# The first microseconds of a two-layer decoder: who loads the first query weights, when each x tile is turned, and what keeps TensorE busy before

## The diff under test

ScalarE's queue now issues the two loads of the first query weights, ahead of its first copy, in place of SyncE. VectorE takes the variance of tile 0 and normalises it before it waits for tile 1; tile 1 is normalised after the low part of the first half of the query weights. TensorE turns tile 0, projects the queries of unit 0, turns tile 1, and then projects keys and values. ScalarE splits each half of the weights ahead of copying the turned tile. The blank matmuls are four instead of six, and small matmuls of the identity with itself (128 columns) stand behind the wait for the identity (one) and between the first turn and the first projection (two).

```diff
--- before.py
+++ after.py
@@ -195,13 +195,14 @@
         ins.then_inc(self.dve_step, 1)
         return self.dve_steps
 
-    def norm_input(self, dve):
-
-        for b in range(B):
-            dve.wait_ge(self.x_loaded[b], 16)
-            self.variance_of_sum(dve, b, self.x[:, b, :])
-        for b in range(B):
-            self.normalise(dve, 0, b, self.x[:, b, :])
+    def input_variance(self, dve, b):
+
+        dve.wait_ge(self.x_loaded[b], 16)
+        self.variance_of_sum(dve, b, self.x[:, b, :])
+
+    def norm_input(self, dve, b):
+
+        self.normalise(dve, 0, b, self.x[:, b, :])
 
     def norm_added(self, dve, k, tile_sum, ready, between):
 
@@ -542,7 +543,7 @@
                            ACT.Copy).then_inc(self.kept, 1)
 
 
-WARM_BEFORE_X = 6
+WARM_BEFORE_X = 4
 
 
 def attention0(core, ctx, ring, ahead):
@@ -634,8 +635,6 @@
         for b in range(B):
             sp.dma_start(x[:, b, :], dram["x"][b]).then_inc(core.x_loaded[b], 16)
         sp.dma_start(ident[:, :], dram["ident"]).then_inc(core.ident_loaded, 16)
-        for c in range(DC):
-            sp.dma_start(w_raw[:, 0, c, 0:GQ], w_in[0, :, c, 0:GQ]).then_inc(first_q_loaded[c], 16)
         sp.dma_start(w_raw[:, 0, :, GQ:GC], w_in[0, :, :, GQ:GC]).then_inc(first_kv_loaded, 16)
         sp.dma_start(rope[:, :, :], dram["rope"].rearrange("s (a d) -> s a d", a=4)).then_inc(core.rope_loaded, 16)
         sp.dma_start(mask[:, :], dram["mask"]).then_inc(core.mask_loaded, 16)
@@ -748,9 +747,14 @@
         pe.wait_ge(core.blank_set, 1)
         core.warm_clock(pe, ps_t, WARM_BEFORE_X)
         pe.wait_ge(core.ident_loaded, 16)
-        for b in range(B):
+        core.keep_clock(pe, ps_t, 1)
+
+        def turn_input(b):
             core.norm_turned(pe, 0, b, lambda c: ps_s[b][:, c * P:(c + 1) * P]).then_inc(xt_done, 1)
-        project(0)
+
+        turn_input(0)
+        core.keep_clock(pe, ps_t, 2)
+        project(0, between=lambda: turn_input(1))
         project(1)
         turn_qk(0)
         core.keep_clock(pe, bank[7], 4)
@@ -846,9 +850,12 @@
             wait_from(act, wo_done, turn_free(m))
             copy_hi(act, oT_h[turn(m)][:, :], ps_o(m)[:, :]).then_inc(ot_hi, 1)
 
-        for b in range(B):
-            x_hi(b)
-            split_first_q(b)
+        for c in range(DC):
+            act.dma_start(w_raw[:, 0, c, 0:GQ], w_in[0, :, c, 0:GQ]).then_inc(first_q_loaded[c], 16)
+        split_first_q(0)
+        x_hi(0)
+        split_first_q(1)
+        x_hi(1)
         split_first_kv()
         split_q(1)
         copy_qk(0)
@@ -1033,10 +1040,14 @@
             dve.wait_ge(ot_hi, m + 1)
             sub_lo(dve, oT_l[turn(m)][:, :], ps_o(m)[:, :], oT_h[turn(m)][:, :]).then_inc(ot_lo, 1)
 
-        core.norm_input(dve)
-        for b in range(B):
-            x_lo(b)
-            split_first_q(b)
+        core.input_variance(dve, 0)
+        core.norm_input(dve, 0)
+        core.input_variance(dve, 1)
+        x_lo(0)
+        split_first_q(0)
+        core.norm_input(dve, 1)
+        split_first_q(1)
+        x_lo(1)
         split_first_kv()
         dve.wait_ge(core.rope_loaded, 16)
         dve.wait_ge(first_q_done, 1)
```

## What the kernel has to compute

```python
def _layernorm(x, axis=-1, eps=1e-05):
    m = jnp.mean(x, axis=axis, keepdims=True)
    v = jnp.var(x, axis=axis, keepdims=True)
    return (x - m) / jnp.sqrt(v + eps)
...
        q = (x @ Wq).reshape(B, S, N_HEADS, HEAD_DIM).transpose(0, 2, 1, 3)
        k = (x @ Wk).reshape(B, S, N_KV_HEADS, HEAD_DIM).transpose(0, 2, 1, 3)
        v = (x @ Wv).reshape(B, S, N_KV_HEADS, HEAD_DIM).transpose(0, 2, 1, 3)
...
    x = x + _L0_attn_ref(_layernorm(x, axis=-1), L0_attn_Wq, L0_attn_Wk, L0_attn_Wv, L0_attn_Wo)
```

## Where the time went without the edit

| what | value |
|---|---|
| time, median of 3 runs | 212.65 us |
| the profiled execution's own time | 212.53 us |
| its span on the slowest core (core 7) | 210.7 us |
| spans of cores 0 to 7 | 209.4, 209.6, 210.2, 209.3, 209.7, 209.6, 209.9, 210.7 us |
| mean granted TensorE clock, core 7, other cores | 0.992, 0.999 to 1.000 |
| share of the chain that ended last: PE, DVE, POOL, DMA | 75%, 10%, 7%, 2% |
| x tiles, core 7: issue to landing | 2.1 and 4.1 us |
| identity, core 7: issued at, issue to landing | 1.65 us, 3.9 us |
| first query, key and value weights, core 7: median issue to landing | 5.3 us |

### Its profile

How to read it: one execution, slowest core, us unless ns; L and a number is a source line. 1 busy time by engine, 2 the same in 40 slices (tenths; PEclk the granted TensorE clock), 3 DMA queues, 4 the chain that set the end, 5 groups by cost and what they waited for, 6 DMA issues and landing times.

```text
span 210.7 us, 4507 instructions; the slowest of 8 cores (209.3 to 210.7 us)
## 1 busy us (share of the span) xinstructions
PE 199.4 (95%) x1487; PEld 184.2 (87%) x1487; DVE 153.7 (73%) x397; ACT 129.8 (62%) x323; POOL 143.6 (68%) x164
## 2 busy tenths in 40 slices
PE   7799989999999999999999999999996999999994
PEld 6497679999888898898999999998795789999993
DVE  1786987966657399664989999995486767488744
ACT  2446877778897730557667776678653459565640
POOL 3107799798795799895979787766642663677641
PEclk9789999999999999999999999999999999999999
DMA  5992469909900699802999999463440005000001
GB/s 89 279 312 78 144 233 215 329 18 299 325 28 2 167 194 219 308 26 37 177 316 327 310 267 314 160 162 140 149 149 0 3 0 149 5 2 3 2 0 50
DMA packets 15047, 31.54 MB, mean 150 GB/s; under 512 B 2304, under 2 KB 7728, under 8 KB 14896
## 3 DMA queue, kind: packets, MB, share of 16 engines
q1 hardware_dynamic: 15024, 31.25, 50.3%
HBM read 30.94 MB, written 0.30 MB: 148 GB/s over the span
## 4 chain that ended last, share of the span: by engine, by line
PE 75%; DVE 10%; POOL 7%; issue 2%; ACT 2%; DMA 2%; DVEq 0%; SPq 0%; POOLq 0%; ACTq 0%
PE bank L122 17%; PE bank L124 16%; PE bank L123 16%; POOL c_pairs L1171 4%; PE bank L677 2%; PE bank L674 2%; PE bank L675 2%; DMA x<-in_x 2%; PE bank L384 2%; PE bank L1722 2%; DVE a_rc L992 2%; DVE a_rs L993 2%; PE bank L386 1%; PE bank L385 1%; PE bank L1927 1%
## 5 line engine op out<-in xcount | busy, mean ns | idle before, releaser
L138 POOL TENSOR_TENSOR f_h_l<-f_h,f_h_h 128x256 fp32r<-128x256 f32 x39 | 32.6, 836 | 24.2 <-ACT f_h_h L134 24.2
L122 PE MATMUL bank<-f_xT_h,in_h 128*128 128x256 f32 (+1 forms) x164 | 46.3, 283 | 0.0
L124 PE MATMUL bank<-f_xT_h,in_l 128*128 128x256 f32 (+1 forms) x164 | 46.1, 281 | 0.0
L123 PE MATMUL bank<-f_xT_l,in_h 128*128 128x256 f32 (+1 forms) x164 | 46.0, 281 | 0.0
L138 POOL TENSOR_TENSOR in_l<-in_raw,in_h 128x512 fp32r<-128x512 f32 x26 | 34.6, 1331 | 2.5 <-ACT in_h L134 1.6
L134 ACT ACTIVATE in_h<-in_raw 128x1024 fp32r<-128x1024 f32 x21 | 22.2, 1058 | 16.4 <-PE bank L124 16.3
L122 PEld LDWEIGHTS bank<-f_xT_h,in_h 128*128 128x128 f32 (+1 forms) x164 | 30.8, 188 | 0.0
L123 PEld LDWEIGHTS bank<-f_xT_l,in_h 128*128 128x128 f32 (+1 forms) x164 | 30.8, 188 | 0.0
L124 PEld LDWEIGHTS bank<-f_xT_h,in_l 128*128 128x128 f32 (+1 forms) x164 | 30.7, 187 | 0.0
L122 PE MATMUL bank<-out_h,f_h_h 128*128 128x256 f32 (+1 forms) x82 | 23.9, 292 | 0.8 <-issue 0.4
L138 DVE TENSOR_TENSOR out_l<-out_raw,out_h 128x512 fp32r<-128x512 f32 x16 | 24.1, 1508 | 0.2
(11 more groups left out here) (232 smaller groups left out, 576.4 us busy)
## 6 DMA issues: line engine op xcount, KB each, us to landing
in_raw<-in_L_in SPq DMA_DIRECT2D x21, 512.0 KB, 6.4
out_raw<-in_L_out SPq DMA_DIRECT2D x21, 256.0 KB, 6.7
a_w_raw<-in_L_attn_in SPq DMA_DIRECT2D x3, 768.0 KB, 6.6
a_wo_raw<-in_L_attn_out SPq DMA_DIRECT2D x4, 512.0 KB, 5.2
taps_sb<-in_taps SPq DMA_DIRECT2D x1, 2048.0 KB, 11.7
f_spread<-weight_rows SPq DMA_DIRECT2D x4, 512.0 KB, 11.1
taps_sb<-delayed SPq DMA_DIRECT2D x1, 1408.0 KB, 13.3
a_w_raw<-in_L_attn_in SPq DMA_DIRECT2D x3, 256.0 KB, 5.3
```

The costliest lines, as they stand in the source:

```text
L122: pe.matmul(out, lh, rh, start=start, stop=False, **more)
L123: pe.matmul(out, lh, rl, start=False, stop=False, **more)
L124: return pe.matmul(out, ll, rh, start=False, stop=stop, **more)
L138: return eng.tensor_tensor(dst, src, hi.bitcast(F32), ALU.subtract)
```

## Expected

Only the first 8 to 10 us, set by loads and short hand-overs, could move; the later chain is nearly all compute. 212.65 - 0.7 (every core) - 0.3 (core 7's clock) = 211.65, predicted as 211.7 us, range 210.8 to 213.0.

## On the chip

New time over old: 1.0187, so slower.

The changed kernel takes 217.12 us (median of 6 runs, 215.21 to 218.37) where the kernel before takes 212.67 us beside it. The ratio is 1.0187, 95% interval 1.0156 to 1.0218: it is slower by 1.9%, outside the range that was given and on the other side of no change. Ratios are formed from undisturbed runs alone and medians from all, so the two differ a little (4.0 and 4.5 us here).

What follows compares the result with a forecast made beforehand.

Steps and rivals of the forecast that it cites:

- The gain of 0.6 to 0.7 us on every core: Start of the kernel: earlier first turn of tile 0 and earlier weights, less 0.4 us, leave 0.6 to 0.7 us.
- 1.0 us by which TensorE would turn tile 0 earlier: Start, read on core 7: tile 0 normalised from about 4.5 us, first turn done near 6.0 instead of 7.05.
- the weights would land about 1 us sooner: First projection, core 0: query weights issued beside x instead of behind it should land about 1 us sooner.
- the 0.4 us taken back for contention: Start: 0.4 us deducted for weights sharing queues with tile 1 and the identity, and for VectorE's serial splitting.
- four blanks would end near 4.3 us and stop holding TensorE: TensorE's start: at 0.78 us each, four blank matmuls end near 4.3 us instead of 5.8, no longer holding it.
- saving 0.3 us by sparing core 7 its slow stretch: Core 7, 0.52 of full clock for 3.30 us: 0.3 us counted for half a chance of avoiding it.
- The strongest way to a loss that the forecast named: First projection: TensorE idles longer, several cores run at 1.2 GHz, losing 1.6 us against 0.7 gained: 213.5 us.
- what the first projection gains or loses lasts to the end: After the first projection: whatever it gains should last, since the later chain is nearly all compute.

## Looking back

### Why the prediction was wrong

The forecast was 211.7 us, a gain of 1.0; measured were 217.12 us, a loss of 4.5 by the medians and 4.0 by the ratio of 1.0187.

The main cause is the new order of the work, made worse by the slow clock that its waits bring on. With only the order changed, loads and blank matmuls left as they were, the kernel takes 216.63 us against 212.58, ratio 1.0176, nearly the whole loss. It works in two steps:

- Waiting. TensorE turns tile 1 behind the queries of unit 0, and ScalarE and VectorE, which go through their lists in order, hold the splitting of the key and value weights and the rotation of the queries behind copying that tile. At full clock the low part of the second group's weights starts 8.57 us after the first projection, on every core, instead of 6.99 in the median and 6.82 at best. ScalarE also takes the weights ahead of copying tile 0, which costs when they land late: with only the order changed, the first projection started 1.46 us after the first copy of weights instead of 0.77, on every core. In the kernel with only the order changed, the cores that kept their clock ended 1.9 us above the median span of before.
- The clock. TensorE, which now stands longer, ran 43 of 96 early matmuls of 512 columns at 0.63 us and more instead of 0.39 to 0.5 (6 of 96 before). The slowest core got about half the clock for 10.5 us. In the kernel with only the order changed, a core that had been busy 0.18 of 2.20 us got 0.52 of the clock for 7.1 us and ended 2.7 us behind one that kept it.

In the changed kernel itself the parts can be estimated from the one with eight blank matmuls, whose clock was full: of its 3.2 us, about 1.6 are the waits behind the first projection and 1.3 the later start of that projection, as x and the identity land late. The 0.8 us by which the changed kernel is slower still is the clock.

Point by point:

- The gain of 0.6 to 0.7 us on every core, from turning tile 0 earlier and having the weights earlier, is the term that failed, and its sign with it. Its first part, 1.0 us by which TensorE would turn tile 0 earlier, was read from core 7, where VectorE waited for tile 1 until 5.35 us and normalised tile 0 at 6.10. On the other seven cores tile 1's variance started at 3.54 to 4.41 us and tile 0 was normalised at 4.37 to 5.16, so there was little to gain: with the loads put back in the changed kernel TensorE began to turn tile 0 at 5.79 us in the median, against 5.80 before. And the forecast followed tile 0 alone: earlier normalised, earlier turned. The path does not end there. The list was checked for what moves ahead, not for what now stands behind tile 1. With the key and value weights split ahead of tile 1's copies the changed kernel took 215.43 us, 1.7 us less by the medians (1.0 by the ratios), and TensorE's wait of 0.99 us ahead of the keys was gone.
- That the weights would land about 1 us sooner was right in kind and too small: their first copy began at 4.56 us in the median instead of 7.19. But the 0.4 us taken back for contention was far too little. Tile 0 landed at 4.2 us instead of 2.9, the identity was 5.55 us under way instead of 3.35 (medians), and tile 0 was turned 1.8 us later instead of 1.0 earlier. With only the loads moved, the kernel took 215.27 us (ratio 1.0119). The Trainium skill states the rule behind it in "DMA: Bandwidth & Descriptors", section "Issuing engines are not separate DMA queues": transfers started by ScalarE, SyncE or GpSimd run on the same 16 DMA engines and interleave. The traces agree, for x and the identity arrived later once ScalarE's loads ran beside them.
- That four blanks would end near 4.3 us and stop holding TensorE: they ended at 4.5 to 4.9 us, since the first blanks take longer than the mean of six, but there was nothing for TensorE to do until the identity came at 6.0 to 7.6 us. Each blank leaves two records. On four of the eight cores all eight records of the four blanks took 0.63 us or more, and on four the shortest took 0.38 to 0.52; of the twelve records of six blanks the shortest took 0.38 on six cores, and of the sixteen of eight blanks on all eight. So on half the cores four blanks ended before the faster pace had set in. In "TensorE: Matmul & The Clock Gate", section "What's actually happening", the Trainium skill says that "the default state is throttled, and activity releases the throttle"; by that rule the traces agree, for every core began its blanks at 0.63 us a record or more and reached 0.38, where it did, only further on.
- Half a chance was given to saving 0.3 us by sparing core 7 its slow stretch. Core 7 got a granted clock of 0.999 in the mean (under which some of its matmuls were slow all the same), but other cores fell instead. The strongest way to a loss that the forecast named was this clock: longer idle time, several cores at 1.2 GHz in the first projection, 213.5 us. It was right in kind and too small; alone, the four blanks with the small matmuls cost 0.6 us (213.44, ratio 1.0029), and it grew only together with the longer waits. With eight blanks the changed kernel had no slow matmul and took 215.79 us, 1.3 us less by the medians (0.8 by the ratios).
- That what the first projection gains or loses lasts to the end held. The slowest core was 4.8 us late with the second group's weights and 4.8 us late at its end.

The parts do not add up: alone they cost about 2.5 (loads), 3.7 (order) and 0.6 us (blanks) by their ratios, together 4.0. Putting the loads back in the changed kernel gave nothing (217.18 us): ScalarE then waits for the weights with tile 0 turned behind it, and five of eight cores still lost their clock. The changed kernel with only the order put back was not run, so how much the order costs beside the moved loads is known only from its parts. What is left when the key and value weights are split first and the blanks are eight was not tried.

### What to carry to other kernels

When a step is moved later in one engine's list, follow what stands behind its result in every other engine's list: here tile 1's turn held back weight splits that did not need it at all. Issue first what the first step needs, and do not start large loads from a second engine beside a small one that everything waits for. Before counting a gain on every core, look at the row on more than the slowest one. A count of blank matmuls fits one arrival time of the real work, and is too small when a change moves the arrival: here eight kept every matmul fast where four left 43 of 96 slow.

### What the runs showed of the hardware that was not expected

The granted clock does not always tell TensorE's pace. On core 7 of the changed kernel it reads 1.00 throughout this stretch (columns: us, busy of each engine, PEclk, DMA share, GB/s), and in the timeline the matmuls in it are as slow as those at 0.50:

```profile
8.30:10.60 2.30, 2.27 (x6) 1.84 (x7) 1.45 (x3) 0.00 (x0) 0.00 (x0) 1.00 0.94 260
```

```profile
9.32 0.63 PE L676 MATMUL bank<-a_w_l,a_xT_h 128*128 128x512 f32 x1
9.75 0.63 PE L673 MATMUL bank<-a_w_h,a_xT_h 128*128 128x512 f32 x1
...
10.58 0.39 PE L676 MATMUL bank<-a_w_l,a_xT_h 128*128 128x512 f32 x1
```

The blanks at the start show the same: 0.63 us a record under a granted clock of 1.00. So early in a program the duration of one form of matmul is the surer sign. From the first of these rows to the second it is 0.43 us, as between those of core 0 at a granted 0.51 (9.56 and 9.99 us); further on, where core 7's rows show 0.39, it is 0.23. The Trainium skill warns in "TensorE: Matmul & The Clock Gate", section "Seeing it yourself", that recorded clock events have been seen to be unreliable; this trace agrees.

The same program also fares differently from core to core: with only the order changed, three cores kept every matmul fast and five did not, and the spans ranged from 211.5 to 214.2 us.
